# Graph layer on one core: SyncE's places a step earlier, and half of the node rows scaled on ScalarE

## The edit

In chunks 2 and 3 of each node block (half of its rows) ScalarE computes relu(x * r - mean * r), with r the reciprocal root, and VectorE only adds `bp`, to four rows at a time; VectorE computes mean * r for each block, 128x32. SyncE's copies out stand about a step earlier in its order, with a slightly closer spacing, the last of them two steps earlier; the fetches move with them, and the last three edge blocks are fetched and scattered each by itself.

```diff
--- before.py
+++ after.py
@@ -112,6 +112,8 @@
         dsd = sb("dsd", [P, 2 * NT])
         drs = [sb(f"drs{i}", [P, 2 * NT]) for i in range(2)]
         dnm = [sb(f"dnm{i}", [P, NT]) for i in range(2)]
+        dnr = [sb(f"dnr{i}", [P, NT]) for i in range(2)]
+        SCALED_BY_ACT = (2, 3)
 
 
         GR = 4
@@ -202,6 +204,7 @@
         w_ready = sem("w_ready")
 
         d_in = [sem(f"d_in{i}") for i in range(DR)]
+        d_scales = sem("d_scales")
         d_xstats, d_ostats = sem("d_xstats"), sem("d_ostats")
         d_relued = sem("d_relued")
         d_biased = sem("d_biased")
@@ -307,6 +310,15 @@
 
         NP = (B + 1) // 2
         NODE_PAIRS = NB // 2
+        ALONE = 3
+        groups = [(2 * p, 2) for p in range((B - ALONE) // 2)] + [(b, 1) for b in range(B - ALONE, B)]
+
+        def slot(i):
+            return (i + 1) % GR
+
+        def scattered_by(i):
+            return 16 * ET * sum(n for k, (_, n) in enumerate(groups[:i]) if slot(k) == slot(i))
+
         ECUT = PF // 16 * 16
         LCUT = LASTP // 16 * 16
 
@@ -468,34 +480,36 @@
             load_ends(2, 0, 1)
             load_attributes(2, 0)
             load_ends(3, 1, 1)
-            def fetch_rows(p):
-                g, n = (p + 1) % GR, min(2 * p + 2, B) - 2 * p
-                sp.wait_ge(rows_stored, 16 * (2 * p + n))
-                if p >= GR:
-                    sp.wait_ge(scattered[g], 16 * 2 * ET * (p // GR))
+            def fetch_rows(i):
+                b, n = groups[i]
+                g = slot(i) * XT
+                sp.wait_ge(rows_stored, 16 * (b + n))
+                if i >= GR:
+                    sp.wait_ge(scattered[slot(i)], scattered_by(i))
                 else:
-                    sp.wait_ge(ends_stored, 16 * (NP - 2 + min((p + 1) // 2, 2)))
-                sp.dma_start(G[:, g * XT:g * XT + n * ET, :],
-                             edge_rows[:, 2 * p * ET:(2 * p + n) * ET, :]).then_inc(rows_in[g], 16)
-
-            keep_at = {11 * (p - NODE_PAIRS) // 5: p for p in range(NODE_PAIRS, NP - 2)}
-            LAST = 11 * (NP - 2 - NODE_PAIRS) // 5
+                    sp.wait_ge(ends_stored, 16 * (NP - 2 + min((i + 1) // 2, 2)))
+                sp.dma_start(G[:, g:g + n * ET, :], edge_rows[:, b * ET:(b + n) * ET, :])\
+                  .then_inc(rows_in[slot(i)], 16)
+
+            keep_at = {53 * (p - NODE_PAIRS) // 25 - 1: p for p in range(NODE_PAIRS, NP - 2)}
+            LAST = 53 * (NP - 2 - NODE_PAIRS) // 25 - 1
             keep_at.update({LAST: NP - 2, LAST + 1: NP - 1})
             fetch_at = {LAST - 1: (0,), LAST + 1: (1, 2), LAST + 2: (3,)}
-            for p in range(GR, NP):
-                at = min(max(LAST + 3 + 10 * (p - GR) // 9, 2 * p + 4), B + 1)
-                fetch_at[at] = fetch_at.get(at, ()) + (p,)
+            for i in range(GR, len(groups)):
+                at = max(LAST + 2 + 13 * (i - GR) // 12, sum(groups[i]) + 1)
+                fetch_at[at] = fetch_at.get(at, ()) + (i,)
+            keep_pair(keep_at.pop(-1))
             for s in range(B - 5):
                 step(s, s % 2, (s + 4) // 2, full=s + 3 < FULL_EA, rows=s >= 2)
-                for p in fetch_at.get(s, ()):
-                    fetch_rows(p)
+                for i in fetch_at.get(s, ()):
+                    fetch_rows(i)
                 if s in keep_at:
                     keep_pair(keep_at[s])
             for s in range(B - 5, B + 2):
                 step(s, s % 2, (s + 4) // 2, x=s + 4 < B, ea=s + 3 < B, full=False,
                      targets=s < B, states=s < B)
-                for p in fetch_at.get(s, ()):
-                    fetch_rows(p)
+                for i in fetch_at.get(s, ()):
+                    fetch_rows(i)
 
 
         @block.gpsimd
@@ -536,21 +550,18 @@
             pool.wait_ge(tabled, 1)
             last_row = pool.to_reg(N - 1)
 
-            def pairs_size(p):
-                return min(2 * p + 2, B) - 2 * p
-
-            def scatter_rows(p):
-                g = (p + 1) % GR
-                pool.wait_ge(rows_in[g], 16 * (p // GR + 1))
-                for t in range(pairs_size(p) * ET):
-                    j = 2 * p * ET + t
+            def scatter_rows(i):
+                b, n = groups[i]
+                g = slot(i)
+                pool.wait_ge(rows_in[g], 16 * (i // GR + 1))
+                for t in range(n * ET):
                     pool.indirect_dma_start(
-                        out, bass.IndirectOffsetOnAxis(ap=scati[:, j:j + 1], axis=0),
+                        out, bass.IndirectOffsetOnAxis(ap=scati[:, b * ET + t:b * ET + t + 1], axis=0),
                         G[:, g * XT + t, :], None, bounds_check=last_row, oob_is_err=False)\
                         .then_inc(scattered[g], 16)
 
-            for p in range(NP - 3):
-                scatter_rows(p)
+            for i in range(len(groups) - ALONE - 1):
+                scatter_rows(i)
 
             pool.wait_ge(state_stored[0], 16 * (B // 2 + 1))
             pool.wait_ge(state_stored[1], 16 * (B // 2))
@@ -562,14 +573,15 @@
             pool.indirect_dma_start(xf[:, :], None, x,
                                     bass.IndirectOffsetOnAxis(ap=dstg[:, 0:1], axis=0))\
                 .then_inc(f_in, 16)
-            for p in range(NP - 3, NP):
-                scatter_rows(p)
+            for i in range(len(groups) - ALONE - 1, len(groups)):
+                scatter_rows(i)
             pool.wait_ge(f_row, 1)
             pool.indirect_dma_start(out, bass.IndirectOffsetOnAxis(ap=fixi[:, 1:2], axis=0),
                                     frow[:, 5, :], None, bounds_check=N - 1, oob_is_err=False)\
                 .then_inc(f_out, 16)
             for g in range(GR):
-                pool.wait_ge(scattered[g], 16 * ET * sum(pairs_size(p) for p in range((g - 1) % GR, NP, GR)))
+                pool.wait_ge(scattered[g], 16 * ET * sum(n for i, (_, n) in enumerate(groups)
+                                                         if slot(i) == g))
             pool.wait_ge(f_out, 16)
 
 
@@ -821,10 +833,18 @@
         @block.scalar
         def _(act):
             def nodes_relu(d, c):
-                act.wait_ge(d_mean, d + 1)
+                by_act = c in SCALED_BY_ACT
+                if by_act:
+                    act.wait_ge(d_scales, d + 1)
+                else:
+                    act.wait_ge(d_mean, d + 1)
                 for t in range(8 * c, 8 * c + 8):
-                    ins = act.activation(DO[d % DR][:, t, :], DX[d % DR][:, t, :], ACT.Relu,
-                                         bias=dnm[d % 2][:, t:t + 1])
+                    o, xr = DO[d % DR][:, t, :], DX[d % DR][:, t, :]
+                    if by_act:
+                        ins = act.activation(o, xr, ACT.Relu, bias=dnr[d % 2][:, t:t + 1],
+                                             scale=drs[d % 2][:, t:t + 1])
+                    else:
+                        ins = act.activation(o, xr, ACT.Relu, bias=dnm[d % 2][:, t:t + 1])
                 ins.then_inc(d_relued, 1)
 
             def nodes_roots(i):
@@ -1080,6 +1100,11 @@
             def nodes_bias(d):
                 for c in range(NCH):
                     dve.wait_ge(d_relued, NCH * d + c + 1)
+                    if c in SCALED_BY_ACT:
+                        for t in range(8 * c, 8 * c + 8, 4):
+                            o = DO[d % DR][:, t:t + 4, :]
+                            ins = dve.tensor_tensor(o, o, rows(bp_b[:, :], 4), ALU.add)
+                        continue
                     for t in range(8 * c, 8 * c + 8):
                         o = DO[d % DR][:, t, :]
                         ins = dve.scalar_tensor_tensor(o, o, drs[d % 2][:, t:t + 1], bp_b[:, :],
@@ -1112,6 +1137,9 @@
                 dve.wait_ge(d_sd, i + 3)
                 dve.reciprocal(drs[par][:, :], dsd[:, :]).then_inc(d_inv, 1)
                 dve.wait_ge(d_inv, i + 3)
+                if i + 2 < NB:
+                    dve.tensor_tensor(dnr[par][:, :], dnm[par][:, :], drs[par][:, 0:NT], ALU.mult)\
+                       .then_inc(d_scales, 1)
 
             def nodes_z(d):
                 for c in range(NCH):
```

## What the kernel has to compute

```
h0  = max(layernorm(x), 0)                      # the layer's input, also its residual
h   = layernorm(h0) * g1 + be1
q, k, v = h @ Wq + bq, h @ Wk + bk, h @ Wv + bv # 2 heads of 64
e   = edge_attr @ We
alpha = sum(q[dst] * (k[src] + e)) / 8          # per edge and head
a   = softmax of alpha over the edges of each target
agg = sum over the edges of a target of a * (v[src] + e)
o   = agg @ Wp + bp + h0
out = x + o + gelu((layernorm(o) * g2 + be2) @ W1 + b1) @ W2 + b2
```

## The kernel as it stood

| | before |
|---|---|
| time, median of 3 | 1534.43 us (1532.86 to 1536.11) |
| profiled execution, its own time | 1538.17 us |
| span of the profile | 1536.4 us |
| DVE (VectorE) busy | 1375.5 us, 90% |
| PE (TensorE) busy | 1195.8 us, 78% |
| POOL (GpSimd) busy | 1143.2 us, 74% |
| ACT (ScalarE) busy | 1110.1 us, 72% |
| SPq L351, SyncE waiting for gathers in `keep_pair` | 111.2 us, 11 times |
| chain that ended last | DVE 30%, POOL 24%, PE 20%, issue 13%, ACT 11% |

### One profiled run, no edit

The page is one execution under the profiler, slowest core; times in us unless marked ns, Lnnn a source line. Parts: engine busy times, 40 slices in busy tenths (PEclk is TensorE's granted clock), DMA queues, the critical chain, the costliest instruction groups (busy, mean ns, idle before and its releaser), DMA issues.

```text
span 1536.4 us, 26759 instructions
## 1 busy us (share of the span) xinstructions
PE 1195.8 (78%) x6932; PEld 912.0 (59%) x6932; DVE 1375.5 (90%) x5323; ACT 1110.1 (72%) x2805; POOL 1143.2 (74%) x1189
## 2 busy tenths in 40 slices
PE   1688777777788888898888887888888888888840
PEld 1355444444455587777766766766767777767620
DVE  7999999999998679989899999999999999998840
ACT  2787777777777567777777787787787887777520
POOL 7777777777777777777767777747777777777775
PEclk9998999898999868988999999899898999998855
DMA  6365555555553434444344444444444434442420
GB/s 151 99 177 163 163 163 163 164 155 167 140 157 112 133 106 137 151 136 143 117 149 151 150 154 153 146 160 154 135 135 135 135 121 134 136 148 93 130 65 14
DMA packets 101540, 210.99 MB, mean 137 GB/s; under 512 B 28594, under 2 KB 40855, under 8 KB 95275
## 3 DMA queue, kind: packets, MB, share of 16 engines
q1 hardware_dynamic: 63632, 174.95, 35.4%
q0 software_dynamic: 37840, 35.32, 9.6%
HBM read 110.55 MB, written 103.51 MB: 139 GB/s over the span
## 4 chain that ended last, share of the span: by engine, by line
DVE 30%; POOL 24%; PE 20%; issue 13%; ACT 11%; SPq 1%; DMA 1%; DVEq 0%; POOLq 0%
POOL out L547 24%; ACT DO L826 7%; DVE rec L1309 3%; PE hid_ps L619 3%; PE k_ps L619 3%; DVE yst L1169 2%; PE v_ps L627 2%; PE tp L603 2%; DVE xst L1153 2%; DVE DO L1085 2%; DVE z L1217 2%; DVE raw L1224 2%; PE q_ps L627 2%; DVE hid L1286 2%; ACT L835 2%
## 5 line engine op out<-in xcount | busy, mean ns | idle before, releaser
L547 POOL DMA_INDIRECT out<-G,scati x392 | 387.8, 989 | 133.8 <-issue 119.2
L524 POOL DMA_INDIRECT G<-in_x,srci x392 | 375.9, 959 | 128.9 <-issue 118.6
L524 POOL DMA_INDIRECT G<-in_x,dstg x392 | 375.1, 957 | 119.5 <-issue 119.5
L826 ACT ACTIVATE DO<-DX,dnm 128x64 f32<-128x64 f32 x800 | 195.7, 334 | 0.0
L1085 DVE SCALAR_TENSOR_TENSOR DO<-DO,drs,bp_b 128x64 f32<-128x64 f32 x800 | 165.8, 282 | 0.0
L681 PEld LDWEIGHTS tp<-wq_s,DO 65*128 65x128 f32 x784 | 115.4, 219 | 70.7 <-ACT DO L871 43.9
L681 PE MATMUL tp<-wq_s,DO 65*128 65x128 f32 x784 | 125.6, 310 | 30.0 <-ACT DO L871 30.0
L1309 DVE TENSOR_TENSOR_SCAN rec<-factors,hid 128x128 f32<-128x128 f32 x392 | 129.2, 401 | 5.5
L929 ACT ACTIVATE DO<-tp 128x512 f32<-128x512 f32 x49 | 29.3, 597 | 132.7 <-PE tp L744 132.7
L603 PE MATMUL tp<-ident,aug_s 128*97 128x128 f32 x392 | 76.9, 326 | 61.6 <-DVE aug_s L1182 57.7
L603 PE MATMUL tp<-ident,z 128*128 128x128 f32 x400 | 70.0, 310 | 65.7 <-DVE z L1118 65.7
(11 more groups left out here) (277 smaller groups left out, 3175.4 us busy)
## 6 DMA issues: line engine op xcount, KB each, us to landing
states<-rec SPq DMA_DIRECT2D x49, 528.0 KB, 3.6
X<-ends SPq DMA_DIRECT2D x49, 512.0 KB
DX<-in_x SPq DMA_DIRECT2D x48, 512.0 KB, 6.8
ends<-G SPq DMA_DIRECT2D x24, 1024.0 KB
out<-OUTS SPq DMA_DIRECT2D x96, 256.0 KB
XD<-ends SPq DMA_DIRECT2D x49, 256.0 KB
edge_rows<-OUTE SPq DMA_DIRECT2D x49, 256.0 KB
G<-edge_rows SPq DMA_DIRECT2D x24, 512.0 KB, 5.0
```

The lines of the kernel that those rows point to most:

```text
L524: pool.indirect_dma_start(G[:, b % GR * XT + t, :], None, x, bass.IndirectOffsetOnAxis(ap=table[:, j:j + 1], axis=0))\
L547: pool.indirect_dma_start(out, bass.IndirectOffsetOnAxis(ap=scati[:, j:j + 1], axis=0), G[:, g * XT + t, :], None, bounds_check=last_row, ...
L826: ins = act.activation(DO[d % DR][:, t, :], DX[d % DR][:, t, :], ACT.Relu, bias=dnm[d % 2][:, t:t + 1])
```

## A guess before measuring

The prediction took GpSimd's stream of indirect DMAs (gathers, then scatters) to set the end. It summed 1534.4 - 14.6 - 7.7 + 2.5 = 1514.6 us and predicted 1514.5 us, range 1508 to 1526 us.

## Timing with the edit

Slower: a run takes 2.8% more time than it did.

The changed kernel takes 1578.14 us (median of 6 runs, 1568.72 to 1582.92) where the kernel before took 1535.27 us (6 runs). The ratio is 1.0285, with a 95% interval of 1.0251 to 1.0318.

The account below looks back on a forecast made before the run.

Parts of the forecast that it names:

- The step that failed first: Node stage on VectorE: cheaper arithmetic saves 1.7 us a block, some 40 us over 25 blocks, little of it reaching the end.
- The second step that failed: GpSimd's indirect DMAs: apart from waits, its own operations and gaps, about 1.3 us per scatter; the change keeps their number.
- The part on SyncE's order: SyncE: last copies out and fetches of groups 1 and 2 come two steps earlier, some 36 us, cutting GpSimd's waits.
- 14.6 us of waiting for edge rows: GpSimd's stream: its 14.6 us wait for edge rows goes, as the second group is fetched before the first is scattered.
- 7.7 us for buffers: GpSimd's stream: copies out moved up by one step take most of its 7.7 us wait for buffers not yet copied out.
- The new wait: GpSimd reaches the last states some 20 us earlier and SyncE may delay edge steps: 2 to 3 us lost.
- The way to the other side: SyncE blocks before edge-step loads for over 17.8 us, GpSimd waits longer than it gained: about 1540 us; chance of slower 0.05.

## Looking back

### Why the prediction was wrong

The forecast was 1514.5 us, a gain of 20 us; the kernel lost 43.

**The main cause of the loss** is that ScalarE's scaled rectification is slower, on the loop that paces the node stage. With a bias and a scale that are both columns of 128 values, a 128x64 activation takes 426 ns where one with the bias alone takes 336 ns, and 16 of them in a row take 5.30 us where they took 3.82. ScalarE and TensorE go round a loop once per node block in which VectorE never makes ScalarE wait, and the mean loop grew from 19.44 to 21.86 us. After 25 blocks the last square root came 57.4 us later, the edge steps, at unchanged pace, ended 55.9 us later, and GpSimd, which had read the last states some 15 us after they had landed, now waited 21.1 us for them. With only the scale operand taken out of these activations the kernel took 1544.54 us instead of 1578.14; with only the new SyncE order kept, and all arithmetic as before, it took 1522.31 us. Against that time the scaled rectifications without the wide additions cost 57.5 us (1579.81), the wide additions without the scale operand 22.2 us (1544.54), and both together 55.8 us.

**The step that failed first** took the node stage to be VectorE's: 40 us saved there, little of it able to reach the end, and so no loss either. Between 70 and 500 us VectorE had been busy 409 of 430 us and ScalarE 337, and I read the busier engine as the limit. The chain that ended last said otherwise: over the whole span the page of the profile listed ScalarE's rectifications with 7% and the matmuls of the up projection (`hid_ps` and `k_ps`, L619) with 3% and 3%, and in order of time it runs over VectorE only up to about 124 us; from there to 494 us no operation of VectorE is in it. One loop of it, before (start us, us, what):

```profile
315.93 1.28 ACT L835
317.61 5.29 ACT DO L826 x23
323.87 1.30 PE hid_ps L619 x2
326.45 1.71 PE q_ps L627 x2
...
335.89 1.28 ACT L835
```

With the scale operand taken out and the wide additions kept, VectorE was busy 216.9 us in the first 13 loops of the node stage where it had been busy 241.7 us, while a loop took 19.41 us instead of 19.31. Relieving VectorE bought nothing. The heavier operation on ScalarE had no term in the sum at all; its price was 1.48 us a block, and 0.94 us more went with TensorE's clock, which was granted at 0.87 on average between 70 and 500 us where it had been 0.91. TensorE's waits for ScalarE ahead of the up projection's first matmuls had doubled, from 40.5 to 82.7 us in all; that they brought the clock down is argued from this and not shown by a run of its own.

**The second step that failed** held that GpSimd's stream keeps its length because the number of its operations does. The number stayed, but the mean gather in the node stage grew from 0.961 to 1.027 us, since VectorE's wide additions held up 24 gathers, about one per block, by 0.8 to 1.27 us (1.75 to 2.22 us instead of 0.94), and the gathers ended 27.9 us later. This cost was hidden behind the larger one: with VectorE's row operations put back the gathers were fast, and the time stayed at 1579.81 us. Where ScalarE's cost is absent it shows, 22.2 us (1544.54 against 1522.31 us), with the gathers ending 25.0 us later.

**The part on SyncE's order** had the mechanism right for the order by itself and one term too small. It said that 14.6 us of waiting for edge rows and 7.7 us for buffers would go, less a new wait for the last states. With the order alone both were gone, and the kernel took 1522.31 us, ratio 0.9933 (0.9901 to 0.9966). The new wait was put at 2.5 us and measured 9.6: the last states had landed some 15 us before GpSimd read them, and now landed 1.7 us earlier still, but GpSimd came to them 26.0 us earlier (at 1445.9 instead of 1471.9 us), 22.3 us from its waits and the rest from slightly shorter operations. In the whole change these terms did not come in either: 17.2 of the 22.3 us of waits remained, since SyncE's places are counted in edge steps, which came some 56 us late, while the scatters began only 27.7 us late.

**The way to the other side** that was named, SyncE blocking in front of loads, did not take place: with the new order alone the kernel is faster, and the edge steps took 892.1 us where they had taken 892.3. In the whole change they did end later, because the node stage did, a reason that was not named.

### What to carry to other kernels

Before work is moved from one engine to another, find the loop that paces the stage: the waits ahead of each engine's operations say who waits for whom, and an engine at 95% may still follow one at 78%. Price the operation on the engine that receives it, extra operands included, and ask what the replacement on the other engine does to its neighbours. When one cost vanishes in an experiment and the time does not move, look for the wait that took its place before calling it free.

### What the runs showed of the hardware

- A second column operand of an activation costs 90 ns busy (336 to 426 ns) and 92 ns from start to start when they follow each other (0.239 to 0.331 us), 39% more for a 128x64 operation.
- Four f32 additions of 128x256 in a row on VectorE, both inputs in SBUF and one repeated over rows, took 1.42 us and stretched GpSimd's indirect DMA begun beside them from 0.94 to as much as 2.21 us. The row operations of 128x64, which read the same two tiles with a multiplication by a column, hardly did (1.01 us at most beside them, and a mean gather of 953 ns, in the kernel with these alone). The 128x512 products, both inputs in SBUF and the second repeating one value over each row of 64, did in part: in the kernel before a gather begun beside them took up to 1.47 us. The 128x512 additions with one input in PSUM left the gathers of before at 0.95 us or less. The Trainium skill, page "SBUF — State Buffer", section "Who interferes with whom", says that a VectorE instruction with two SBUF inputs contends with a GpSimd instruction that reads SBUF. The wide additions agree with that, with up to 1.27 us, and so do the products, with up to 0.53 us; the row operations, which also have two SBUF inputs, show next to none. Why they differ was not tried.
- Where ScalarE is slower in the node stage, TensorE's granted clock is lower: between 70 and 500 us it was 0.87 in each of the three kernels with the scaled rectifications, and 0.91, 0.90 and 0.90 in the three without. Most loops in which it fell were longer: before, 18.27 us at 1.00 and 19.96 at 0.91; after, 19.75 us at 1.00 and 21.14 and 22.50 at 0.92 and 0.77. An early loop of before (66.15 to 84.43 us) took 18.28 us at 0.91, so not every low stretch costs time.
